# Softmax attention of a four-layer kernel: row maxima of two heads in one operation, rows loaded by quarters, products of zeros, other orders of work

## The diff under test

The row maxima of both heads of a pair are taken by one operation over two PSUM banks, and the banks are claimed in twos. `lr` runs four times per sequence in place of two, each for a quarter of the rows with one pair of heads per transfer (runs of 2 KB, 16 transfers a step), and `a` waits for its quarter. A new step `fill` multiplies zeros by zeros, twice 512 columns, into a bank that nobody reads then; 26 of them stand in TensorE's list. The lists of all five engines but GpSimd's are new.

```diff
@@ ORDERS, the parts the text speaks of @@
     "sync": """
-        x0.load x1.load g0.load s0.load c0.load m0.hot m0.load s0.sp s0.lr0 s0.lr1 s0.ms0 s0.ml0 s0.ms1 s0.ml1 s1.sp
-        s1.lr0 s0.ms2 s0.ml2 s0.ms3 s0.ml3 s1.lr1 s1.ms0 s1.ml0 s1.ms1 s1.ml1 s1.ms2 s1.ml2 s1.ms3 s1.ml3 c0.out
-        c1.out c0.end""",
+        x0.load x1.load g0.load s0.load c0.load m0.hot m0.load s0.sp s0.lr0 s0.lr1 s0.lr2 s0.lr3 s0.ms0 s0.ml0 s0.ms1
+        s0.ml1 s1.sp s1.lr0 s1.lr1 s0.ms2 s0.ml2 s0.ms3 s0.ml3 s1.lr2 s1.lr3 s1.ms0 s1.ml0 s1.ms1 s1.ml1 s1.ms2 s1.ml2
+        s1.ms3 s1.ml3 c0.out c1.out c0.end""",
...
     "tensor": """
...
-        m1.dn8 s0.a16@5 s0.a17@3 m1.wb12@0 m1.dn9 s0.a18@2 s0.a19@4 s0.mx0@7 m1.dn10 m1.dn11 m1.dn12 s0.a20@5 s0.a21@6
-        s0.a22@0 s0.b0@2 s0.a23@7 s0.a24@1 s0.b1@4 s0.b2@2 s0.b3@4 s0.a25@6 s0.a26@0 s0.a27@2 s0.b4@4 s0.b5@6 s0.b6@4
...
-        s1.o11 s1.b30@0 s1.b31@4 s1.o12@6 s1.o13 s1.o14 s1.o15 s1.ot1@7 c0.xt@0 s1.ot2@1 s1.ot3@4 s1.at@1 s1.y@5
-        c0.k@4 c0.v@3 c0.r@2 c1.xt@2 c1.k@7 c1.r@6 c1.v@7""",
+        x0.warm g0.xt@0 x0.fill0@1 g0.vf0@2 c0.set@4 g0.vf1@6 g1.xt@5 g0.k@1 g0.q@0 g1.q@5 g1.vf0@2 g0.D@6 g0.G0@7
...
+        m1.ub11@4 m1.wb8@6 s0.a7@2 s0.a8@0 m1.ua12@7 s0.a9@2 m1.dn6 s0.mx0@7 m1.ub12@0 m1.wb9@1 m1.wb10@2 m1.wb11@3
+        m1.wb12@4 m1.dn7 m1.dn8 m1.dn9 s0.a10@0 s0.a11@6 m1.dn10 m1.dn11 s0.a12@2 m1.dn12 s0.b0@0 s0.b1@6 s0.b2@4
...
+        s1.ot3@3 s1.at@0 s1.y@6 c0.r@7 x0.fill14@4 x0.fill15@4 x0.fill16@4 x0.fill17@6 x0.fill18@6 x0.fill19@6
+        x0.fill20@6 x0.fill21@6 x0.fill22@6 c0.k@6 c0.v@6 x0.fill23@4 c1.xt@4 x0.fill24@5 x0.fill25@5 c1.k@5 c1.r@4
+        c1.v@5""",
...
@@ -253,9 +246,11 @@
     c.neg_half = sb("neg_half", [P, 4 * TILES])
     c.zero = sb("zero", [P, 1])
     c.spare = sb("spare", [P, 1])
+    c.nothing = sb("nothing", [P, P], BF16)
     c.x_loaded = [sem(f"x{g}_loaded") for g in range(c.groups)]
     c.consts = sem("consts_ready")
     c.ident_bf_ready = sem("ident_bf_ready")
+    c.nothing_set = sem("nothing_set")
     psum = ctx.enter_context(nc.psum_tensor("psum", [P, BANKS, 512], F32))
     c.banks = Banks(psum, parse_order(ORDERS["tensor"]))
     c.chains = {name: sem(name + "_chain") for name in ("vector", "gpsimd")}
@@ -276,11 +271,18 @@
 
     def vector(dve, name, n, g):
         dve.wait_ge(c.consts, CONSTS)
+        dve.memset(c.nothing[:, :], 0.0).then_inc(c.nothing_set, 1)
         dve.tensor_copy(c.ident_bf[:, :], c.ident[:, :]).then_inc(c.ident_bf_ready, 1)
 
     def tensor(pe, name, n, g):
 
-
+        if name == "fill":
+            unread = c.banks.claim(pe, "x", name, n, g, c.nothing_set, 1)
+            pe.wait_ge(c.nothing_set, 1)
+            zeros = c.nothing[:, :].unsqueeze(1).broadcast_to([P, TILES, P])
+            for _ in range(2):
+                pe.matmul(unread, c.nothing[:, :], zeros, start=True, stop=True)
+            return
         pe.wait_ge(c.ident_bf_ready, 1)
         wide = c.ident_bf[:, :].unsqueeze(1).broadcast_to([P, TILES, P])
         for _ in range(WARM_UP):
@@ -787,10 +789,12 @@
     PRODUCTS = PARTS * PARTS * DH
     ZEROS_END = PAIR - PARTS
     HALF_PAIRS = HALF // 2
+    QUAD_PAIRS = HALF_PAIRS // 2
     VW = DH + 1
     SCALE = float(DH) ** -0.5
-    A_N = H * TILES
+    A_N = HALF * TILES
     QUAD_ROWS = 4 * TILES
+    QUAD_STEPS = 2 * TILES
     B_N = H * TILES // 2
     SLOTS = 3
     UNITS = 3
@@ -811,7 +815,7 @@
     xn = sb("xn", [P, TILES, D])
     xn_t = sb("xn_t", [P, SEQ])
     parts = sb("parts", [P, 2, PARTS, SEQ], F32R)
-    maxima = sb("maxima", [P, 2, A_N])
+    maxima = sb("maxima", [P, 2, QUADS, 2, QUAD_STEPS])
     q_rows, k_rows = [], []
     for i in range(SLOTS):
         q_rows.append(sb(f"q_rows{i}", [P, HALF_PAIRS, SEQ], F32R))
@@ -839,7 +843,7 @@
     taken = {n: sem(n + "_taken") for n in per_seq}
     upper = {n: sem(n + "_upper_ready") for n in ("q", "k")}
     parts_stored, max_stored = sem("parts_stored"), sem("max_stored")
-    rows_loaded = [sem(f"rows_loaded{i}") for i in range(SLOTS)]
+    rows_loaded = [sem(f"rows_loaded{i}") for i in range(2 * SLOTS)]
     max_loaded = sem("max_loaded")
     b_filled, exp_done, pv_done, o_taken = sem("b_filled"), sem("exp_done"), sem("pv_done"), sem("o_taken")
     x_done = c.attention_done
@@ -856,20 +860,23 @@
                 sp.dma_start(parts_dram[g, i].rearrange("a c t -> c a t"), parts[:, i, :, :].bitcast(F32)).then_inc(parts_stored, 16)
         if name == "lr":
 
+            half = 2 * g + n // 2
+            slot = half % SLOTS
             sp.wait_ge(rows_set, (1, 3, 4)[slot])
             sp.wait_ge(parts_stored, 32 * (g + 1))
             if half >= SLOTS:
-                sp.wait_ge(b_filled, B_N // 2 * (half - SLOTS + 1))
-            pairs = slice(n * HALF_PAIRS * SEQ, (n + 1) * HALF_PAIRS * SEQ)
-            q_src, k_src = (parts_dram[g, i].rearrange("a (e d p) t -> e d a (p t)", e=2, d=DH) for i in range(2))
-            of_part = [DH, PARTS, HALF_PAIRS * SEQ]
-            for e in range(2):
-                for a in range(PARTS):
-                    rows = slice(e * PAIR + a * PARTS * DH, e * PAIR + (a + 1) * PARTS * DH)
-                    sp.dma_start(q_rows[slot][rows, :, :].bitcast(F32).rearrange("r p t -> r (p t)"),
-                                 q_src[e, :, a, pairs].unsqueeze(1).broadcast_to(of_part)).then_inc(rows_loaded[slot], 16)
-                    sp.dma_start(k_rows[slot][rows, :, :].bitcast(F32).rearrange("r p t -> r (p t)"),
-                                 k_src[e, :, :, pairs]).then_inc(rows_loaded[slot], 16)
+                sp.wait_ge(b_filled, B_N // QUADS * (2 * (half - SLOTS) + n % 2 + 1))
+            q_src, k_src = (parts_dram[g, i].rearrange("a (e d p) t -> e p d a t", e=2, d=DH) for i in range(2))
+            for p in range(QUAD_PAIRS):
+                pair, in_slot = n * QUAD_PAIRS + p, n % 2 * QUAD_PAIRS + p
+                for e in range(2):
+                    for a in range(PARTS):
+                        rows = slice(e * PAIR + a * PARTS * DH, e * PAIR + (a + 1) * PARTS * DH)
+                        sp.dma_start(q_rows[slot][rows, in_slot, :].bitcast(F32),
+                                     q_src[e, pair, :, a].unsqueeze(1).broadcast_to([DH, PARTS, SEQ]))\
+                          .then_inc(rows_loaded[2 * slot + n % 2], 16)
+                        sp.dma_start(k_rows[slot][rows, in_slot, :].bitcast(F32), k_src[e, pair])\
+                          .then_inc(rows_loaded[2 * slot + n % 2], 16)
         if name == "ms":
             quad = QUADS * g + n
             sp.wait_ge(taken["mx"], quad + 1)
@@ -940,8 +947,8 @@
             act.copy(attn_t[:, :], c.banks.at("s", "at", 0, g)).then_inc(taken["at"], 1)
 
     def tensor(pe, name, n, g):
-        def claim():
-            return c.banks.claim(pe, "s", name, n, g, taken[name], per_seq[name] * g + n + 1)
+        def claim(pair=False):
+            return c.banks.claim(pe, "s", name, n, g, taken[name], per_seq[name] * g + n + 1, pair=pair)
 
         if name == "xt":
             pe.wait_ge(xn_ready, g + 1)
@@ -964,17 +971,22 @@
             mm.then_inc(filled[name], 1)
         if name == "a":
 
-            pair, j, e = n // (2 * TILES), n % (2 * TILES) // 2, n % 2
+            pair, j = n // TILES, n % TILES
             half = 2 * g + pair // HALF_PAIRS
-            if pair % HALF_PAIRS == 0 and j == 0 and e == 0:
-                pe.wait_ge(rows_loaded[half % SLOTS], 16 * 4 * PARTS * (half // SLOTS + 1))
-            rows = slice(e * PAIR, e * PAIR + ZEROS_END)
-            pe.matmul(claim(), q_rows[half % SLOTS][rows, pair % HALF_PAIRS, j * P:(j + 1) * P],
-                      k_rows[half % SLOTS][rows, pair % HALF_PAIRS, :], start=True, stop=True).then_inc(filled[name], 1)
+            if pair % QUAD_PAIRS == 0 and j == 0:
+                quad = 2 * (half % SLOTS) + pair % HALF_PAIRS // QUAD_PAIRS
+                pe.wait_ge(rows_loaded[quad], 16 * 4 * PARTS * QUAD_PAIRS * (half // SLOTS + 1))
+            ps = claim(pair=True)
+            for e in range(2):
+                rows = slice(e * PAIR, e * PAIR + ZEROS_END)
+                mm = pe.matmul(ps[:, e, :], q_rows[half % SLOTS][rows, pair % HALF_PAIRS, j * P:(j + 1) * P],
+                               k_rows[half % SLOTS][rows, pair % HALF_PAIRS, :], start=True, stop=True)
+            mm.then_inc(filled[name], 1)
         if name == "mx":
 
-            pe.wait_ge(taken["a"], A_N * g + QUAD_ROWS * (n + 1))
-            pe.transpose(claim()[0:QUAD_ROWS, 0:P], maxima[:, g % 2, QUAD_ROWS * n:QUAD_ROWS * (n + 1)], c.ident[:, :]).then_inc(filled[name], 1)
+            pe.wait_ge(taken["a"], A_N * g + QUAD_STEPS * (n + 1))
+            pe.transpose(claim()[0:QUAD_ROWS, 0:P], maxima[:, g % 2, n].rearrange("p e r -> p (e r)"), c.ident[:, :])\
+              .then_inc(filled[name], 1)
         if name == "b":
 
             at = B_N * g + n
@@ -1062,8 +1074,7 @@
                .then_inc(taken[part], 1)
         if name == "a":
```

(29 more changed lines are left out.)

44 lines of the change are left out of this document (added).

## The program it belongs to

```python
    def _L1_attn_ref(X, W_qkv, b_qkv, W_out, b_out):
        NUM_HEADS = 16
        QKV_DIM = EMBED_DIM // NUM_HEADS    # 128 // 16 = 8
        qkv = (jnp.einsum('bse,ef->bsf', X, W_qkv) + b_qkv).reshape(B, S, NUM_HEADS, 3 * QKV_DIM)
        q, k, v = jnp.split(qkv, 3, axis=-1)
        attn = jnp.einsum('bqhd,bkhd->bhqk', q, k) / jnp.sqrt(jnp.float32(QKV_DIM)).astype(X.dtype)
        attn = jax.nn.softmax(attn, axis=-1)
        out = jnp.einsum('bhqk,bkhd->bqhd', attn, v).reshape(B, S, NUM_HEADS * QKV_DIM)
        out = jnp.einsum('bse,ef->bsf', out, W_out) + b_out
        return out

    x = x + _layernorm(_L0_attn_ref(_layernorm(x, axis=-1), ...), axis=-1)
    x = x + _layernorm(_L0_ffn_ref(_layernorm(x, axis=-1), ...), axis=-1)
    x = x + _layernorm(_L1_attn_ref(_layernorm(x, axis=-1), L1_attn_W_qkv, L1_attn_b_qkv, L1_attn_W_out, L1_attn_b_out), axis=-1)
    x = x + _layernorm(_L1_ffn_ref(_layernorm(x, axis=-1), ...), axis=-1)
```

## The kernel as it stood

| | |
|---|---|
| time, median of 3 runs | 319.63 us |
| profiled execution, its own time | 319.4 us |
| its span, slowest core | 317.7 us |
| PE, DVE, ACT busy | 265.6, 235.9, 158.7 us |
| mean granted TensorE clock, cores 0 to 7 | 0.91 to 0.926 |
| 50 to 80 us: PE busy, granted clock | 25.51 us, 0.83 |
| 200 to 230 us: PE, DVE, ACT busy | 26.63, 27.22, 16.82 us |
| 230 to 260 us: PE, DVE, ACT busy | 27.90, 27.26, 19.90 us |

### Its profile

One profiled execution on the slowest core, in us unless ns is written; L12 is line 12 of the kernel. 1 busy time (PEld: TensorE's weight loads), 2 busy tenths in 40 slices (PEclk: granted clock), 3 DMA queues, 4 the chain that ended last, 5 costly groups with the idle time before them and its releaser, 6 DMA issues.

```text
span 317.7 us, 5497 instructions; the slowest of 8 cores (313.6 to 317.7 us)
## 1 busy us (share of the span) xinstructions
PE 265.6 (84%) x2014; PEld 148.0 (47%) x2014; DVE 235.9 (74%) x620; ACT 158.7 (50%) x226; POOL 56.3 (18%) x52
## 2 busy tenths in 40 slices
...
DMA packets 14471, 11.63 MB, mean 37 GB/s; under 512 B 5086, under 2 KB 12849, under 8 KB 13932
## 3 DMA queue, kind: packets, MB, share of 16 engines
...
## 4 chain that ended last, share of the span: by engine, by line
PE 64%; DVE 20%; ACT 5%; issue 4%; SPq 3%; POOL 1%; DMA 1%; DVEq 0%; POOLq 0%; ACTq 0%
PE psum L666 15%; DVE sa_maxima L1066 8%; PE psum L686 8%; PE psum L1002 8%; PE psum L988 5%; PE psum L972 5%; PE psum L674 2%; SPq L359 2%; ACT sa_probs L930 2%; DVE sa_xn L219 1%; PE psum L1407 1%; PE psum L1339 1%; PE psum L955 1%; PE psum L1347 1%; PE psum L1417 1%
## 5 line engine op out<-in xcount | busy, mean ns | idle before, releaser
L1066 DVE TENSOR_REDUCE sa_maxima<-psum 128x1 f32<-128x512 f32 x128 | 79.4, 679 | 6.7 <-PE psum L972 6.5
L930 ACT ACTIVATE sa_probs<-psum 128x1024 f32<-128x1024 f32 x64 | 62.1, 1026 | 20.1 <-PE psum L988 19.8
L666 PE MATMUL psum<-me_xn_t,weights_up 128*128 128x512 f32 (+1 forms) x104 | 52.6, 638 | 0.7 <-ACT me_xn_t L610 0.7
L988 PE MATMUL psum<-sa_q_rows,sa_k_rows 64*128 64x512 f32 x128 | 31.0, 487 | 9.6 <-DVE sa_maxima L1066 5.0
L1002 PE MATMUL psum<-sa_probs,sa_v_one 128*32 128x512 f32 x256 | 34.0, 640 | 0.1
L622 ACT ACTIVATE me_first<-psum,weights_up_bias 128x512 f32<-128x512 f32 (+1 forms) x26 | 17.6, 685 | 31.5 <-PE psum L666 26.6
L972 PE MATMUL psum<-sa_k_rows,sa_q_rows 62*128 62x512 f32 x128 | 32.9, 472 | 0.5 <-DVE sa_maxima L1066 0.2
L666 PEld LDWEIGHTS psum<-me_xn_t,weights_up 128*128 128x128 f32 (+1 forms) x104 | 18.6, 197 | 19.9 <-issue 15.8
L686 PEld LDWEIGHTS psum<-weights_down,me_hidden 128*128 128x128 f32 (+1 forms) x208 | 25.7, 197 | 4.6 <-issue 3.6
L753 DVE SCALAR_TENSOR_TENSOR me_both<-psum,weights_up_bias,me_first 128x512 f32<-128x512 f32 (+1 forms) x26 | 20.0, 781 | 9.8 <-PE psum L666 4.6
L988 PEld LDWEIGHTS psum<-sa_q_rows,sa_k_rows 64*128 64x128 f32 x128 | 13.3, 192 | 29.4 <-ACT sa_probs L930 10.3
...
...
## 6 DMA issues: line engine op xcount, KB each, us to landing
...
sa_q_rows<-max_scratch SPq DMA_DIRECT2D x16, 8.0 KB
```

The costliest lines, as they stand in the source:

```text
L666: pe.matmul(ps[0:size[n], :], up[k][:, n * P:n * P + size[n]], xn_t[:, g % 2, :], start=True, stop=True)\
L930: act.activation(probs[:, unit % UNITS, n % 2 * 2:n % 2 * 2 + 2, n % 4 // 2, :], c.banks.pair_at("s", "b", n, g), ACT.Exp)\
L988: mm = pe.matmul(ps[:, e, :], k_rows[half % SLOTS][rows, pair % HALF_PAIRS, kb * P:(kb + 1) * P], q_rows[half % SLOTS][rows, pair % HALF_P ...
L1066: dve.tensor_reduce(maxima[:, g % 2, column:column + 1], c.banks.at("s", "a", n, g), AX.X, ALU.max)\
```

## Measured

The kernel now needs 10.3% more time.

The changed kernel takes 352.82 us (median of 4 runs, 352.04 to 353.69), the kernel before 319.93 us in the same comparison (median of 4 runs). The ratio is 1.103, with a 95% interval of 1.100 to 1.107: 33 us slower. In some executions the cores of a die run at a lowered clock and the kernel takes longer (one of these four of the kernel before, 339.62 us, and all seven of its runs beside the first four experiments), so kernels are compared by the other executions alone, in which the kernel before took 319.5 to 320.2 us and stands at 319.8 us for all experiments.

The account below looks back on a forecast made before the run. VectorE was taken to set the pace in the softmax attention. From 319.6 us, less 5 (maxima), plus 1 (loads), less 2 and 1 (zeros) and 1 (orders), it forecast about 311.5 us, 8 times in 10 within 304 to 322 us.

Parts of the forecast that it names:

- the price of issuing a small transfer: Row loads in SyncE's queue: 0.43 us for each small one, the first 64 ending at 186 us; no loss, or 1 us.
- The way to the other side: Row loads: at 0.69 us a quarter-size transfer, 64 end at 199 us, first maxima stored 15 us late; about 326 us.
- Merged maxima: Softmax attention, VectorE: 64 maxima of 1024 elements at 1.15 us replace 128; 5 to 12 us saved, 5 us counted.
- sets the pace: Softmax attention, about 168 to 271 us: VectorE taken as limit, its row maxima 79.4 us, 8% of the span.
- Zeros: TensorE's waits: products of zeros may raise the granted clock; 2 us in the last 28 us, 1 us in early layers.
- New orders: Attention: new orders fill some of its waits; 1 us gained.

Follow-up runs that it names:

- the first four experiments: Load change alone in the kernel before, 363.3 us; changed kernel with loads of before, 325.2 us, that with maxima in two operations, 326.3 us; changed kernel with 64 transfers, 319.4 us.

## Looking back

### Why the prediction was wrong

The prediction was 311.5 us, a gain; the measured time is 352.8 us. Its points in turn.

**The step that failed: the price of issuing a small transfer.** The prediction took 0.43 us for one of the 128 small row loads, from a plain weight load at the start of the kernel, instead of 0.68 us, which the very loads in question had cost, and so found "no loss, or 1 us". Loads of 32 KB were issued at 0.69 us each, as those of 64 KB (in the kernel with 64 transfers) and of 128 KB (before). The price did not hang on the size, and the row to take was that of the same line of the kernel. The loads of one sequence so filled SyncE's queue for 44 us.

**The main cause of the 33 us** is that the stores of the row maxima stand behind those loads in SyncE's queue. In the changed kernel they were issued 13.1, 15.4 and 7.6 us after the maxima were ready, and TensorE, then VectorE and ScalarE, ran dry: TensorE waited 28.1 us for returning maxima, and from 237 to 247 us no engine was busy. With all 128 loads kept and only the stores and loads of maxima given to GpSimd, the kernel took 324.6 us. With 64 transfers instead of 128, all else as changed, it took 319.4 us (one run); with the 32 of before, 325.2 us. The 128 loads alone, put into the kernel before, made it 363.3 us (one run).

**The way to the other side was named, but at less than its price.** The prediction said that at 0.69 us the first maxima come 15 us late, and gave 326 us. The first store came 13.1 us after its maxima were ready: this was near. It counted one such delay. There were three, since the loads of the second sequence stand ahead of maxima twice more: those of the third quad of heads of the first sequence were held 15.4 us, those of the first quad of the second sequence 7.6 us. Its chance of 0.15 for slower came of pricing by the wrong row; the rows read were enough to see 0.69 us.

**Merged maxima, forecast 5 us.** The estimate of 1.15 us for 1024 elements was near: 1.22 us alone, 3.49 to 3.60 us for three in a row. VectorE was freed of 4.3 us. The Trainium skill (VectorE: DVE Perf Modes, its cycle table with a fixed part of 120 cycles for a PSUM source at 0.96 GHz) gives, as an estimate, 1.19 us for 1024 elements and 0.66 us for 512; the traces have 1.22 and 0.68 us, 2 to 3% more. But the step from busy time to the end of the kernel failed: with the maxima in two operations again, the kernel was only 1.1 us slower (326.3 against 325.2 us, both with the loads of before), inside the spread of its runs. That VectorE "sets the pace" was read from 79.4 us of work, 6.7 us of waiting and 8% of the chain of waits. But three lines of TensorE's attention products had 18% of that chain (8, 5 and 5%), and with the loads of before in the changed kernel VectorE waited 17 us for TensorE. What merging is worth in the orders of before was not run.

**Zeros, forecast 3 us (2 in the last layer, 1 in the early ones).** The mechanism was right: without them the kernel with the loads of before took 329.3 us in place of 325.2 us. The places were off: in the profiled executions about 3.6 us lay before the attention, and 1.5 us behind it, where the zeros stand in the chain themselves (3.88 us for 18 of them in one place).

**New orders, forecast 1 us.** They are not a gain where the loads are those of before: there the attention took 149.8 us from the store of q and k to the last output product, against 141.0 us in the kernel before, at a granted clock of 0.56 to 1.00 in 10 us stretches from 205 to 275 us where the kernel before had 0.83 to 1.00. With 64 transfers of 64 KB it took 146.5 us. A part is a wait that the kernel before did not have: TensorE came to the first products of the attention before their rows had landed and waited 6.5 us, with 64 transfers 2.2 us. How much of the rest is the lists, the banks taken in twos or the clock was not taken apart.
